# Expert loop: the remainder of the experts' rows ahead of the keys' block transposes on VectorE

## The diff under test

In each slot VectorE used to take the block transposes of the keys' unit first (where the slot has one) and hidlo after them. Now hidlo comes first and the transposes behind it. No operation, buffer, wait or signal is added or taken away.

```diff
@@ -1004,9 +1004,9 @@
                     for h in range(2):
                         n2 = (m * PARTS + t) * 2 + h
                         hidden(m, n2, h)
+                        hidden_low(n2, h)
                         for u in units_at(n2 - BLOCK_LAG):
                             key_blocks(u)
-                        hidden_low(n2, h)
 
             for m in range(GROUPS):
                 moe_vec(m)
```

## The computation

```python
# the experts (first block)
def body(acc, params):
    w_gu, w_d, ce = params
    gu = x @ w_gu.T
    g, u = jnp.split(gu, 2, axis=-1)
    h = jax.nn.silu(g) * u
    return (acc + h @ w_d.T * ce[:, None], None)
out, _ = jax.lax.scan(body, jnp.zeros_like(x), (gate_up_proj, down_proj, combine.T))
...
# the keys (second block's attention), 16 heads of 128
k = (encoder_hidden_states @ Wk).reshape(B, Skv, H, D)
k = rmsnorm(k, gk)
scores = jnp.einsum('bqhd,bkhd->bhqk', q, k) * scale
```

## Baseline

| | us |
|---|---|
| median of 3 runs | 570.18 |
| lowest to highest | 569.52 to 571.77 |
| profiled execution, its own time | 573.11 |
| its span in the profile | 571.3 |
| PE busy (of the span) | 549.4 (96%) |
| DVE busy | 434.8 (76%) |
| ACT busy | 338.4 (59%) |
| POOL busy | 337.8 (59%) |
| granted TensorE clock, mean | 0.989 of full speed |

### Its profile

One profiled execution on the slowest core, in us unless ns is written; L12 is line 12 of the kernel. 1 busy time (PEld: TensorE's weight loads), 2 busy tenths in 40 slices (PEclk: granted clock), 3 DMA queues, 4 the chain that ended last, 5 costly groups with the idle time before them and its releaser, 6 DMA issues.

```text
span 571.3 us, 9299 instructions
## 1 busy us (share of the span) xinstructions
PE 549.4 (96%) x3013; PEld 458.4 (80%) x3013; DVE 434.8 (76%) x865; ACT 338.4 (59%) x919; POOL 337.8 (59%) x343
## 2 busy tenths in 40 slices
PE   9999999999999999997799999999999999999997
PEld 5778888888778787875688888887888888788886
DVE  3866777787678776867777788879889999964743
ACT  4878655656545654434566666666776665674332
POOL 4440767678666765504677777778788888830100
PEclk9999999999999999997899999999999999999999
DMA  7600464646456574400011111100000000000011
GB/s 251 286 1 10 115 178 130 171 153 176 141 136 195 140 185 153 140 14 11 19 56 47 48 46 47 33 21 9 20 20 21 18 20 20 10 1 1 1 38 37
DMA packets 38855, 44.55 MB, mean 78 GB/s; under 512 B 4668, under 2 KB 29948, under 8 KB 38556
## 3 DMA queue, kind: packets, MB, share of 16 engines
q1 hardware_dynamic: 38364, 44.02, 25.9%
q10 hardware_dynamic: 448, 0.01, 0.0%
HBM read 34.45 MB, written 9.57 MB: 77 GB/s over the span
## 4 chain that ended last, share of the span: by engine, by line
PE 58%; DMA 16%; DVE 12%; SPq 6%; issue 3%; ACT 3%; POOL 1%; DVEq 0%; ACTq 0%; POOLq 0%
DMA turned<-kblk 16%; PE bank L283 16%; PE bank L284 15%; PE bank L285 15%; SPq L388 6%; PE bank L1439 3%; PE bank L1413 3%; DVE smax L1075 2%; DVE qlo L1064 1%; DVE olo L1093 1%; DVE PTlo L1088 1%; PE bank L1260 1%; PE bank L1381 1%; PE bank L1286 1%; PE bank L1228 1%
## 5 line engine op out<-in xcount | busy, mean ns | idle before, releaser
L533 POOL TENSOR_TENSOR Pm<-Pm,prec 128x512 f32<-128x512 f32 x64 | 69.2, 1082 | 48.9 <-DVE nbias L1079 32.7
L757 ACT ACTIVATE Pm<-bank,nbias,qsc 128x256 f32<-128x256 f32 x128 | 71.9, 575 | 40.5 <-DVE nbias L1079 40.5
L690 ACT ACTIVATE hidhi<-hid 128x512 fp32r<-128x512 f32 x48 | 30.4, 633 | 87.4 <-DVE hid L992 85.4
L283 PE MATMUL bank<-XThi,wlo 128*128 128x512 f32 x192 | 74.8, 390 | 0.0
L284 PE MATMUL bank<-XThi,whi 128*128 128x512 f32 x192 | 74.7, 389 | 0.0
L285 PE MATMUL bank<-XTlo,whi 128*128 128x512 f32 x192 | 74.7, 389 | 0.0
L489 POOL TENSOR_TENSOR wlo<-wraw,whi 128x768 fp32r<-128x768 f32 x24 | 45.8, 1912 | 36.4 <-ACT whi L696 35.5
L988 DVE TENSOR_TENSOR act<-act,CE 128x512 f32<-128x512 f32 x48 | 50.6, 1053 | 20.6 <-ACT act L684 20.4
L996 DVE TENSOR_TENSOR hidlo<-hid,hidhi 128x512 fp32r<-128x512 f32 x48 | 48.9, 1019 | 15.2 <-ACT hidhi L690 13.0
L1075 DVE TENSOR_REDUCE smax<-bank 128x2 f32<-128x512 f32 x64 | 43.8, 685 | 12.7 <-PE bank L285 12.6
L1088 DVE TENSOR_TENSOR PTlo<-bank,PThi 128x512 fp32r<-128x512 f32 x64 | 40.9, 679 | 3.6 <-ACT PThi L762 3.6
(11 more groups left out here) (196 smaller groups left out, 1682.1 us busy)
## 6 DMA issues: line engine op xcount, KB each, us to landing
wraw<-in_moe SPq DMA_DIRECT2D x24, 384.0 KB, 7.3
turned<-kblk SPq DMA_DIRECT2D x32, 256.0 KB, 2.2
kraw<-turned SPq DMA_DIRECT2D x128, 64.0 KB, 2.0
wqraw<-in_wq SPq DMA_DIRECT2D x32, 128.0 KB, 2.1
CE<-combine SPq DMA_DIRECT2D x7, 512.0 KB
wo<-in_wo SPq DMA_DIRECT2D x1, 2048.0 KB, 13.6
wff<-in_wff SPq DMA_DIRECT2D x10, 192.0 KB, 2.5
x<-in_x SPq DMA_DIRECT2D x2, 512.0 KB, 7.3
```

Of the source, the lines that this page charges most:

```text
L283: mm(out, wl_, mhi, start=start, stop=False, skip_group_check=True)
L533: nc.gpsimd.tensor_tensor(pm, pm, prec[par][:, b, :].unsqueeze(2).broadcast_to([P, 2, SEQ]), ALU.mult).then_inc(s_norm, 1)
L757: act_(Pm[par][:, b, i, :], bank[4 + b][:, tile_cols(i, SEQ)], ACT.Exp, bias=nbias[:, b, i:i + 1], scale=qsc[par][:, 2 * b + i:2 * b + i + ...
```

## On the chip

Change in run time: +0.64%.

The changed kernel takes 574.25 us (median of 11 runs, 572.49 to 578.85) against 570.47 us (11 runs, 568.93 to 573.27): ratio 1.0064, 95% interval 1.0038 to 1.0090, so 2.2 to 5.1 us slower. The forecast was 568.7 us, range 565.0 to 573.4 us.

What follows compares the result with a forecast made beforehand. The prediction took TensorE to bound the expert loop, with up to 3.8 us of its waits for the remainder removable and about 1.5 us kept: 570.2 - 1.5 = 568.7 us, range 565.0 to 573.4 us.

Steps and rivals of the forecast that it cites:

- The transpose had filled exactly the wait for ScalarE.: VectorE, ordinary slot: the 0.70 us transpose ran while ScalarE made the rounded copy, so the remainder gains nothing by going first.
- Part of that is free, because VectorE sits 16.4 us waiting for the activation.: VectorE behind the remainder: the moved transpose partly fits into 16.4 us of waiting for the activation; the rest delays the next row.
- The mean, 4.03 us, is just below TensorE's.: VectorE's period per slot: 4.21 us with a transpose, 3.51 us without, mean 4.03 us, against 4.11 us for TensorE.
- the 4.11 us of the prediction: TensorE's period per slot in the expert loop: 193.1 us between the first and last remainder, over 47 steps.
- Up to 3.8 us of TensorE's idle time can go.: TensorE's four waits for hidlo, behind late stores, total 3.8 us; about 1.5 us of that was expected to be kept.
- The way to the other side: VectorE becomes pacemaker at 4.21 us in 32 transpose slots, 3.2 us more, store waits stay: 573.4 us; slower by over 0.5%: 0.21.

## Review

### Why the prediction was wrong

The prediction was that the kernel becomes 1.5 us faster; it became 3.7 us slower, 0.64% (0.38 to 0.90%). The expert loop has 48 slots, by turns of the first and the second half of the tokens. In each VectorE makes the product hid and the remainder hidlo, which TensorE needs, and in 32 of them a transpose. **Main cause:** in the slots of the first half VectorE had no idle time left behind the remainder. The transpose used to fill VectorE's wait for ScalarE's rounded copy (0.70 us). Moved behind the remainder it leaves that wait empty and delays the next product. In every second slot of the first half the step from one hid to the next grew from 3.41 to 4.01 us, four slots from 16.28 to 16.88 us (from slot 26 on from 16.13 to 16.73 us), and TensorE by itself needs 16.32 us for four. So VectorE's chain, which had kept just ahead of TensorE, now falls behind it, and TensorE takes 16.89 us for four slots (121.01 to 137.90). With the order changed in the slots of the first half alone the kernel lost 0.55% (0.31 to 0.80%), in those of the second half alone 0.06% (-0.20 to 0.32%). With a third buffer for the turned blocks, so that no store was waited for, the old order took 569.12 us and the new one 573.02 us: the order by itself costs 3.9 us.

- **"The transpose had filled exactly the wait for ScalarE."** Right. After the change VectorE waits for the rounded copy in all 48 slots, 35.1 us, against 16 slots and 13.0 us before.
- **"Part of that is free, because VectorE sits 16.4 us waiting for the activation."** This is the first step that failed. The 16.4 us are a total over slots of two kinds, and it was spent on both. All but 0.8 us of it lies in the second half's slots, where ScalarE rounds a weight tile (0.83 us) and sums squares between the rounded copy and the next silu: silu ended at 116.74, the transpose at 116.29. In the first half's slot ScalarE ran silu directly behind the rounded copy, ready at 111.41, and VectorE came to the product at 112.83. The trace of the kernel before has both kinds side by side: act follows hidlo without a wait at 110.03 and waits 1.11 us for silu at 114.00. The first half's slots in between differ again: from slot 26 on they have a transpose too, but ScalarE sums squares ahead of their silu, and they grew only from 3.26 to 3.38 us.
- **"The mean, 4.03 us, is just below TensorE's."** This is the term that was mis-sized, and it turned the sign. It added up VectorE's instructions and its wait for the copy (4.21 us with a transpose, 3.51 us without) and averaged the slots. But in the second half's slots the step is not that sum: it is the ring hid, rounded copy, weight tile, squares, silu, act, hid, 4.67 to 4.79 us in either order. The mean of the ring with the first half's steps was 4.07 us before and 4.22 us after (from slot 26 on 4.03 and 4.18 us). TensorE's side was off as well: the 4.11 us of the prediction hold its waits, and without them a slot takes 4.08 us. A product whose input is ready still waits behind what stands ahead of it on VectorE: input ready at 111.41, start at 112.83. The Trainium skill (TensorE: Matmul & The Clock Gate, section "Architectural detail: the array is 16× 32×32, not 1× 128×128") says of the queues that VectorE and ScalarE work through theirs strictly in order, and the trace agrees.
- **"Up to 3.8 us of TensorE's idle time can go."** The size was right: with the third buffer and the old order the kernel gained 0.54% (0.29 to 0.80%), 3.1 us, and its times drew together to 568.0 to 570.2 us. The change did take the waits for stores out of its own two profiles (0 and 0.7 us, from 9.5 and 8.7 us). But TensorE didn't get the time: the remainder became late in 14 or 15 slots by a little instead of in 5 by more.
- **The way to the other side**, VectorE as the pacemaker at 573.4 us, was what happened, with another sum. It put 0.10 us on 32 slots and kept the waits for the stores. In truth the loss of 0.60 us fell on one slot in four, less the slack that VectorE had (0.04 us in four slots, later 0.19 us), and the waits for the stores nearly went. That its 573.4 us come near the 574.25 us measured is luck. It was given one chance in five, though the forecast's own margin between the two paces was only 0.08 us in 4.11.

Settled is the sign, the place (first half) and the price of the order (3.9 us). Open is the balance with the stores. The order's 3.9 us less 3.1 us for the waits would make the change only about 1 us slower. The profiled executions agree with that: 574.10 and 572.32 us with the change, 573.11 and 571.32 us without, 1.0 us apart in either pair. The timed runs say 3.7 us. Two things blur the comparison. The medians of the unchanged kernel on the four occasions were 570.47, 571.09, 570.99 and 572.35 us, so a balance struck across occasions is uncertain by about 2 us; that is also enough to explain why the new order seems to gain from the third buffer (ratio 1.0013 in place of 1.0064), where its two profiles show at most 0.7 us of waits for stores. And the part of the span behind the loop (from the last matmul of hidlo to the end) took 314.6 to 316.6 us in the ten profiles, in no relation to the order, so that single profiles can't settle 2 us. That executions which were not profiled wait for stores more, or less, is possible and was not seen.

With short transposes (a quarter of the block, 0.30 us) behind the remainder the step was 3.61 us and four slots 16.47 us, still over 16.32, and half of the loss stayed (ratio 1.0033). VectorE then waited 8.8 us for stores, in a profile of that kernel's slowest execution. How the rest divides between the two was not measured.

### What to carry to other kernels

An instruction that stands in front of another may cost nothing because it fills a wait that is there anyway. Before it is moved, look at what it filled, and at whether the place it goes to is empty in every kind of slot; a total over slots with different work hides that. Compare the pace of the whole ring (through all engines, over one full period of the schedule) with that of the engine that bounds the loop: 16.28 us kept up with TensorE's 16.32 us, 16.88 us did not. Take the bounding engine's pace from a stretch in which it waits for nothing, and not from the whole loop divided by its steps, which holds the waits (here 4.08 against 4.11 us). Where an instruction is held up by a late transfer, another buffer takes the wait away without touching the order: here it gave 0.54%, where the reordering lost 0.64%.

### What the runs showed of the hardware

VectorE's subtraction for hidlo takes 0.69 us alone and, in the changed kernel, up to 1.32 us where it overlaps a two-operand product on GpSimd (in the kernel before once 1.91 us, beside the longer remainder of a weight tile). After the change, hidlo at 110.96 took 1.32 us and hidlo at 114.97 took 0.69 us; GpSimd's timeline of the same stretch:

```profile
110.69 1.04 POOL L501 TENSOR_TENSOR kn<-kraw,rk 128x512 f32<-128x512 f32 x1
115.75 1.85 POOL L489 TENSOR_TENSOR wlo<-wraw,whi 128x768 fp32r<-128x768 f32 x1 [4.02 <-ACT whi L696]
```

The transposes didn't stretch: 697 to 709 ns for all 32, though some ran wholly beside a product of GpSimd. Nor did hid, with one operand in PSUM: 0.69 us with and without GpSimd beside it. The Trainium skill (Perfetto Trace Analysis, Optimizing Scalar/DVE Operations) says that GpSimd and VectorE share an SBUF read port, which fits with these rows; no run here isolates it. Since the order of VectorE's work sets what overlaps with GpSimd, the mean of hidlo changed with it, from 1.02 to 0.94 us.
